# Feed-forward with a three-tap convolution: the middle tap goes to PSUM, the left tap is added from there, the right tap is made by GpSimd, and two small PSUM tiles share a bank

### What does this kernel compute?

```python
def reference(x, ...):
    ...
    x = x + _L0_ffn_ref(_layernorm(x, axis=-1), L0_ffn_w1, L0_ffn_conv_w, L0_ffn_conv_b, L0_ffn_w2)   # the part that changes
    ...

def _L0_ffn_ref(x, w1, conv_w, conv_b, w2):
    def act_quant(x):
        scale = 127.0 / jnp.clip(jnp.max(jnp.abs(x), axis=-1, keepdims=True), 1e-05)
        return jnp.clip(jnp.round(x * scale), -128, 127) / scale
    def weight_quant(w):
        scale = 1.0 / jnp.clip(jnp.mean(jnp.abs(w)), 1e-05)
        return jnp.clip(jnp.round(w * scale), -1, 1) / scale
    def bit_linear(x, w):
        ...
        return jnp.einsum('bsd,hd->bsh', xq, wq)
    def depthwise_conv1d(x_bcl, w, b):      # three taps along the sequence
        y = jax.lax.conv_general_dilated(x_bcl, w, window_strides=(1,), padding=[(1, 1)], ..., feature_group_count=x_bcl.shape[1])
        return y + b[None, :, None]
    h = bit_linear(x, w1)                   # 512 -> 2048
    h = depthwise_conv1d(h.transpose(0, 2, 1), conv_w, conv_b).transpose(0, 2, 1)
    h = jax.nn.silu(h)
    return bit_linear(h, w2)                # 2048 -> 512
```

### Which lines change?

Before, ScalarE made the middle tap into `y` and the right tap into `side`, VectorE added the left tap to `y` in place, and GpSimd added `side`. After it, ScalarE makes the middle tap alone, into one PSUM tile `middle`; VectorE adds the left tap to that and writes `y`; GpSimd makes the right tap into `side` with a multiplication by one column and then adds it. ScalarE writes `middle` again only when VectorE has read it. To free a PSUM bank, the transposes of the front (`front`) and the rows of scales (`scales_bank`) share one, and the two halves of the front are flipped and copied one chunk later. VectorE's scale-down waits for the right addition of four chunks before. GpSimd's iterations are written out one by one instead of in part in a loop.

```diff
--- before.py
+++ after.py
@@ -1449,9 +1449,9 @@
 
         product = [pb(f"product{i}", [P, 512]) for i in range(2)]
         out = [pb(f"out{i}", [P, 512]) for i in range(TPS)]
-        front = pb("front", [P, 2, 512], F16)
-
         scales_bank = pb("scales_bank", [P, 512])
+        front = scales_bank[:, :].bitcast(F16).rearrange("p (i n) -> p i n", i=2)
+        middle = pb("middle", [P, 512])
 
         w2_in = sem("w2_in"); small_in = sem("small_in"); zeroed = sem("zeroed")
         first_summed = sem("first_summed"); half_summed = sem("half_summed"); sums_ready = sem("sums_ready"); weights_made = sem("weights_made")
@@ -1462,7 +1462,7 @@
         front_ready = sem("front_ready"); front_copied = sem("front_copied")
         row_ready = sem("row_ready"); row_copied = sem("row_copied")
         product_ready = sem("product_ready"); scaled_down = sem("scaled_down")
-        taps_made = sem("taps_made"); left_added = sem("left_added"); right_added = sem("right_added")
+        taps_made = sem("taps_made"); side_made = sem("side_made"); left_added = sem("left_added"); right_added = sem("right_added")
         hidden_made = sem("hidden_made")
         tops_made = sem("tops_made"); tops_flipped = sem("tops_flipped"); wide2_made = sem("wide2_made")
         row2_ready = sem("row2_ready"); row2_copied = sem("row2_copied")
@@ -1528,11 +1528,17 @@
                 for j in range(HC):
                     scale_up(j + 2)
                     if has_middle:
+                        pool.wait_ge(scaled_down, HC * b + j + 1)
+                        nc.gpsimd.tensor_scalar(side[:, j % BUF, :], padded[:, j % BUF, 2:S + 2], conv_w[:, j, 2:3],
+                                                None, ALU.mult).then_inc(side_made, 1)
                         pool.wait_ge(left_added, HC * b + j + 1)
+                        pool.wait_ge(side_made, HC * b + j + 1)
                         nc.gpsimd.tensor_tensor(y[:, j % BUF, :], y[:, j % BUF, :], side[:, j % BUF, :], ALU.add
                                                 ).then_inc(right_added, 1)
 
-            iterations(pool, iteration)
+            pool.wait_ge(small_in, 32)
+            for b in range(B + 1):
+                iteration(b, b % 2, b < B, b > 0, b + 1 < B)
 
         @block.tensor
         def _(pe):
@@ -1548,6 +1554,7 @@
             def flip(n, pair):
 
                 pe.wait_ge(rounding, TPS * n + 2 * pair + 2)
+                pe.wait_ge(row_copied, n + 1)
                 at_least(pe, front_copied, TPS // 2 * n + pair)
                 for i in range(2):
                     for k in range(KD):
@@ -1612,8 +1619,8 @@
                         first(b, j + 2, 1 - parity)
                     if has_front and j == 7:
                         scales_row(b + 1)
-                    if has_front and j in (8, 11):
-                        flip(b + 1, j // 11)
+                    if has_front and j in (9, 12):
+                        flip(b + 1, j // 12)
                     second(j - LAG)
                     if not has_back and j < HC:
 
@@ -1625,7 +1632,10 @@
 
                 if has_middle:
                     pe.wait_ge(tops_made, b + 1)
-                    at_least(pe, row_copied, b + 1 + has_front)
+                    if has_front:
+                        pe.wait_ge(front_copied, TPS // 2 * (b + 2))
+                    else:
+                        at_least(pe, row2_copied, b)
                     for i in range(TPS):
                         last = nc.tensor.transpose(scales_bank[:, i * P:(i + 1) * P], tops[:, 0, i * P:(i + 1) * P],
                                                    core.ident[:, :])
@@ -1697,11 +1707,10 @@
             def taps(b, j):
 
                 act.wait_ge(scaled_down, HC * b + j + 1)
-                at_least(act, hidden_made, HC * b + j + 1 - BUF)
-                nc.scalar.activation(y[:, j % BUF, :], padded[:, j % BUF, 1:S + 1], ACT.Identity,
-                                     bias=column(conv_b, j % HC), scale=conv_w[:, j % HC, 1:2])
-                nc.scalar.activation(side[:, j % BUF, :], padded[:, j % BUF, 2:S + 2], ACT.Copy,
-                                     scale=conv_w[:, j % HC, 2:3]).then_inc(taps_made, 1)
+                at_least(act, left_added, HC * b + j)
+                nc.scalar.activation(middle[:, :], padded[:, j % BUF, 1:S + 1], ACT.Identity,
+                                     bias=column(conv_b, j % HC), scale=conv_w[:, j % HC, 1:2]
+                                     ).then_inc(taps_made, 1)
 
             taps(0, 0)
 
@@ -1739,8 +1748,8 @@
                                 to_whole(b + 1, 2 * j - 7)
                             elif j == 8:
                                 copy_row(b + 1, 1 - parity)
-                            elif j in (9, 12):
-                                copy_front(b + 1, j // 12, 1 - parity)
+                            elif j in (10, 13):
+                                copy_front(b + 1, j // 13, 1 - parity)
                     silu(HC - 1)
                 if not has_back:
                     act.wait_ge(columns_ready, 1)
@@ -1795,8 +1804,7 @@
 
             def scale_down(b, j, parity):
                 dve.wait_ge(product_ready, HC * b + j + 1)
-                at_least(dve, taps_made, HC * b + j + 1 - BUF)
-                at_least(dve, left_added, HC * b + j + 1 - BUF)
+                at_least(dve, right_added, HC * b + j + 1 - BUF)
                 nc.vector.tensor_tensor(padded[:, j % BUF, 1:S + 1], product[j % 2][:, :], down_row[:, parity, :],
                                         ALU.mult).then_inc(scaled_down, 1)
 
@@ -1829,8 +1837,9 @@
                         scale_down(b, j + 2, 1 - parity)
                     if has_middle:
                         dve.wait_ge(taps_made, HC * b + j + 1)
+                        at_least(dve, hidden_made, HC * b + j + 1 - BUF)
                         nc.vector.scalar_tensor_tensor(y[:, j % BUF, :], padded[:, j % BUF, 0:S],
-                                                       conv_w[:, j, 0:1], y[:, j % BUF, :], ALU.mult, ALU.add
+                                                       conv_w[:, j, 0:1], middle[:, :], ALU.mult, ALU.add
                                                        ).then_inc(left_added, 1)
                     for g in range(len(GROUPS) - 2):
                         if has_middle and j == GROUPS[g][1] + 2:
```

### What does the profiler show before the change?

How to read it: one execution, slowest core, us unless ns; L and a number is a source line. 1 busy time by engine, 2 the same in 40 slices (tenths; PEclk the granted TensorE clock), 3 DMA queues, 4 the chain that set the end, 5 groups by cost and what they waited for, 6 DMA issues and landing times. The chain is left out here.

```text
span 2777.7 us, 43447 instructions
## 1 busy us (share of the span) xinstructions
PE 2369.4 (85%) x14611; PEld 1235.9 (44%) x14791; DVE 1542.1 (56%) x2416; ACT 1036.8 (37%) x1682; POOL 1093.7 (39%) x936
## 2 busy tenths in 40 slices
PE   8799965566666589999999689999999999999991
PEld 5466642222222255555555334444444444444440
DVE  4688879899998556665666742222223222322226
ACT  2355547778887444544455311111111111111110
POOL 0144422677777411233334672042246510561205
PEclk9799986888899789999999789999999999999995
DMA  6400013334444800011011264344355533554527
GB/s 240 138 2 2 2 62 125 125 125 164 168 166 172 300 6 10 11 40 41 36 41 62 107 165 108 64 123 104 89 138 155 133 93 79 148 147 102 138 63 268
DMA packets 340546, 295.99 MB, mean 107 GB/s; under 512 B 249077, under 2 KB 252149, under 8 KB 339909
## 3 DMA queue, kind: packets, MB, share of 16 engines
q1 hardware_dynamic: 317381, 214.58, 26.6%
q0 software_dynamic: 23040, 79.72, 9.0%
HBM read 101.77 MB, written 136.64 MB: 86 GB/s over the span
## 5 line engine op out<-in xcount | busy, mean ns | idle before, releaser
L2145 PE MATMUL e_gate_up<-weights,keys 128*128 x3337 | 745.3, 380 | 20.3 <-issue 16.6
L2209 DVE TENSOR_TENSOR e_mid<-e_gate,e_gate_up 128x512 f32<-128x512 f32 x142 | 97.7, 688 | 764.2 <-ACT e_gate L2184 764.2
L2145 PEld LDWEIGHTS e_gate_up<-weights,keys 128*128 128x128 bf16 x3408 | 334.0, 98 | 419.9 <-issue 19.4
L2158 PE MATMUL e_out<-weights,e_mid_t 128*128 x1668 | 377.5, 379 | 3.5 <-ACT e_y_rows L2192 0.9
L2184 ACT ACTIVATE e_gate<-e_gate_up 128x512 f32<-128x512 f32 x142 | 84.8, 597 | 640.9 <-PE e_gate_up L2145 640.9
L2158 PEld LDWEIGHTS e_out<-weights,e_mid_t 128*128 128x128 bf16 x1704 | 166.7, 98 | 203.2 <-issue 3.7
L1601 PE MATMUL f_out<-f_w,hidden 128*128 128x512 f16 x512 | 141.2, 402 | 100.0 <-ACT hidden L1720 99.4
L860 POOL TENSOR_TENSOR a_e<-a_e,a_total 128x616 f32<-128x616 f32 x64 | 76.5, 1215 | 377.4 <-DVE a_total L1221 377.3
L1532 POOL TENSOR_TENSOR f_shared<-f_shared 128x512 f32<-128x512 f32 x128 | 180.1, 1408 | 100.3 <-DVE f_shared L1832 100.3
L1521 POOL TENSOR_TENSOR hidden<-hidden,f_up_row 128x512 f32<-128x512 f32 x128 | 179.4, 1412 | 86.6 <-ACT f_up_row L1752 86.6
L2043 POOL TENSOR_TENSOR e_token<-e_token 1x1 f32<-1x1 f32 x6 | 1.1, 183 | 506.2 <-PE e_out L2158 506.2
(11 more groups left out here) (295 smaller groups left out, 3854.4 us busy)
## 6 DMA issues: line engine op xcount, KB each, us to landing
sorted_x<-f_zero_row SPq DMA_DIRECT2D x8, 8448.0 KB, 24.3
raw_weights<-in_w POOLq DMA_DIRECT2D x88, 512.0 KB, 4.3
sorted_y<-f_zero_row SPq DMA_DIRECT2D x1, 18176.0 KB, 72.1
sorted_y<-e_y_rows SPq DMA_DIRECT2D x71, 256.0 KB
x<-in_x SPq DMA_DIRECT2D x4, 2048.0 KB, 20.9
out<-x SPq DMA_DIRECT2D x32, 256.0 KB
hidden<-in_w_t SPq DMA_DIRECT2D x1, 4096.0 KB, 18.0
f_shared<-in_w_t SPq DMA_DIRECT2D x1, 4096.0 KB, 13.6
```

The costliest lines, as they stand in the source:

```text
L2145: last = nc.tensor.matmul(gate_up[half][:, part, :], x_t[:, u, a, k, :], plan.weights13[:, bass.ds(expert % 2, 1), b, k, col:col + 512], s ...
L2158: last = nc.tensor.matmul(out[:, :], mid_t[:, u, j // (MC // 2), a, j % (MC // 2), :], plan.weights2[:, bass.ds(expert % 2, 1), b, j, :], ...
L2209: nc.vector.tensor_tensor(mid[:, half, :], gate[:, half, :], gate_up[half][:, 1, :], ALU.mult).then_inc(mid_made, 1)
```

### What were the times without the change?

| | before |
|---|---|
| time, median of 3 (lowest to highest) | 2756.41 us (2753.48 to 2756.77) |
| span of the profiled execution | 2777.7 us |
| feed-forward part in the span | about 400 to 940 us |
| one middle iteration, 611.7 to 673.2 us | 61.5 us |
| in it: VectorE busy / ScalarE / GpSimd / TensorE | 56.07 / 49.34 / 44.49 / 38.71 us |
| in it: the reduction over 5 chunks (L1817) at 658.52 us | 4.63 us |
| from the start of the reduction over chunks 10 to 13 (669.26 us) to GpSimd's first scaling of the next iteration (681.66 us) | 12.4 us |

### What did the forecast say?

GpSimd's path was put at 61.5 us per middle iteration, leaving nothing to win, with ScalarE's waits for the left tap on top: 6 x 6 us plus about 5 us gave 2756 + 41 = 2797 us, range 2760 to 2835.

### Faster or slower?

Run time went up by 4.8%.

| | before | after |
|---|---|---|
| time, median of 4 (lowest to highest) | 2756.59 us (2753.48 to 2760.99) | 2885.35 us (2880.51 to 2900.18) |
| ratio, 95% interval | | 1.0477 (1.045 to 1.0505) |
| span of the profiled execution | 2777.7 us | 2881.9 us |
| one middle iteration | 61.2 us | 78.4 us |

The change costs 129 us, 4.8%. The period of the iterations is read from ScalarE's copy of the scales at each turn, which is made eight times. The first fence is from the view of that tile in the kernel before, the second from the kernel after; the two times are the starts of the first and the last copy.

What follows compares the result with a forecast made beforehand.

Steps and rivals of the forecast that it cites:

- GpSimd's own work just filling the period it had before: Middle feed-forward iteration: GpSimd's path comes to 61.5 us, so nothing is left to win even without waits.
- ScalarE's waits adding the whole loss: Middle iterations: ScalarE's tap of the next chunk waits for VectorE's left tap, 3 to 10 us more per iteration.
- The left tap would fall from 1.19 to 0.74 us: VectorE's left tap, with the middle tap in PSUM: 1.19 us in the median should become about 0.74 us.
- the slow cases of GpSimd's additions would vanish: GpSimd's additions, slowed by overlap with the left tap: 1.27 us each instead of up to 1.73.
- the 7 us an iteration that were forecast: VectorE in a middle iteration: 16 x 0.45 = 7 us less from faster left taps.
- GpSimd would need 3.15 us a chunk: GpSimd's work on a chunk: 1.27 + 1.27 + 0.61 = 3.15 us where it took 2.8.
- its path from the first scaling through the turn: GpSimd to chunk 13's addition 46.6 us, with semaphores 48; Silu 1 more, tail 12.4: 61.5 us.
- the price of the multiplication by a column: GpSimd's right tap: estimated at about 0.61 us, what its 512-element cast takes.
- ScalarE's wait for the left tap would add 3 to 10 us an iteration: One PSUM buffer for the middle tap delays ScalarE's next tap and everything behind it; charged as 6 x 6 us.
- 41 were charged for all iterations together: Whole feed-forward part: 6 x 6 us plus about 5 us from the first and last iterations, added to 2756 us.
- The first and last iterations were put down for 5 us: First and last feed-forward iterations: about 5 us more together, beside the 6 x 6 us.
- The shared bank and the later front copies: Second front copy, now one chunk later, waits behind ScalarE's tap; part of the 3 to 10 us per iteration.

### Why was the prediction wrong?

The forecast was slower, with GpSimd's own work just filling the period it had before and ScalarE's waits adding the whole loss. Slower was right. The size was not: 2797 us were predicted with a range up to 2835, and 2885 us were measured. In the kernel after, GpSimd sets the pace: 4.20 us a chunk without a wait, 67 us for 16 chunks, and 11 us of waiting for the next scales at the turn of the iteration make 78 us, the whole period. But taking that away doesn't bring the time back. Two causes make up the loss of 129 us, and each alone is nearly or fully enough for it: GpSimd's multiplication by a column (moved alone into the kernel before, it cost 145 us), and the wait of ScalarE for the left tap of the chunk before, which a single PSUM tile for the middle tap forces (added alone to the kernel before, it cost 101 us; everything of the change but GpSimd's multiplication cost 127 us). They overlap, so they don't add.

- The left tap would fall from 1.19 to 0.74 us, and the slow cases of GpSimd's additions would vanish. Right: 0.739 us in the median and 0.749 at most, additions 1.28 us at most. VectorE won the 7 us an iteration that were forecast. It was no longer the engine that mattered.
- GpSimd would need 3.15 us a chunk, and with that its path from the first scaling through the turn would be the 61.5 us of before. Wrong, and the first failed step: the price of the multiplication by a column was taken from a cast of the same size, 0.61 us. It took 1.56 us, 2.6 times that, so a chunk takes 4.2 us and GpSimd runs without a pause. With this price the forecast's own path is 14 x 0.95 = 13.3 us longer, about 75 us before any wait (an estimate). The trace before had no row of such a multiplication on this engine. With a plain copy in its place, which took exactly 0.61 us, the kernel took 2847 us: the wrong price is worth 39 us of the 88 us by which the forecast fell short.
- ScalarE's wait for the left tap would add 3 to 10 us an iteration; 6 us were charged, and for six iterations, though seven have a middle and a back. Mis-sized, and the second failed step: the mechanism was named and is real, but with the multiplication at the price that was forecast, the kernel with the plain copy still had a period of 72.7 us, 11.5 above before, and a first turn 8.6 us later. 7 x 11.5 + 8.6 = 89 us, where 41 were charged for all iterations together. So even at the price that was forecast the time, 2847 us, lies above the range. The forecast followed what stands behind the waiting tap in ScalarE's order, and doesn't name TensorE, which is in the ring: ScalarE's rounding stands behind the waiting tap, the second product behind the rounding, and the first product behind the second in TensorE's order; then VectorE's next left tap waits for that product. With both taps on ScalarE, rounding ahead of the tap gave back 17 of 127 us; how the rest divides between the front copies, Silu and the plain delay of the taps was not measured. Nor did the forecast count that TensorE comes back at a lower clock after such waits: with the wait alone its busy time of an iteration rose from 38.4 to 42.8 us for the same products.
- The first and last iterations were put down for 5 us. In the trace the first turn comes 8.6 us late. The first iteration has no scaling for GpSimd to do, but ScalarE's waits are there too; with both taps on ScalarE and one PSUM tile it comes 14 us late (509.6 against 495.6 us).
- The shared bank and the later front copies: named among the waits, and small: 7.4 us alone.

What stays open: the wait alone cost 101 us and the bank alone 7 us, together 109, while all of the change but GpSimd's multiplication cost 127. Some 12 of the 18 us between come from the seven periods and 6 from ahead of the first turn, by the starts of the copies of the scales; they were not traced to one part. The candidates are that the shared bank and the later front add up with the wait (in that kernel TensorE waited 7.4 us an iteration for the front copies and 5.3 us for the row of scales; with the wait alone 0.7 us and nothing), and that GpSimd's iterations are written out, which was not tried alone. VectorE's scale-down also waits for GpSimd's addition of four chunks before in that kernel, but its trace shows no wait of the scale-down for GpSimd. The 101 and 127 us were measured with the right tap on ScalarE, 0.71 us a chunk that stands in the ring; the full change doesn't have it there, and the 89 us of the kernel with the copy are the nearest measure of the waits in it. A second PSUM tile for the middle tap wasn't tried either: the kernel holds eight already, two of products, four of outputs, the shared one and `middle`.

### What carries over to other kernels?

Price an operation that moves to GpSimd by a row of the same operation on GpSimd; where the trace has none, bound it by the dearest row of that size (here the 1.27 us two-tile addition, still too low), not by the cheapest. When a change replaces several buffers by one, write down the ring that the new wait closes through every engine's program order, TensorE included: here one added semaphore wait cost 101 us with no engine given more to do. And when a new bottleneck explains the whole time, still take it away once: another of nearly the same size can be hidden behind it, as waits that look like slack.

### What did the runs show of the hardware?

- GpSimd on a 128x512 f32 tile, input and output in SBUF: copy 0.61 us, product with a column repeated as a second tensor 1.04 us, sum of two tiles 1.27 us, `tensor_scalar` with a column 1.56 us. The form with the scalar operand is the slowest of the four. The Trainium skill, "GPSIMD Engine Reference", section 4.1 Engine selection, says that one-input operations run at about line rate there and two-input ones about half as fast as on VectorE; the copy agrees (0.61 us, where VectorE's scale-down of a tile of that size takes 0.68), the multiplication by a column does not, and the measurement decides.
- VectorE's left tap and GpSimd's two-tile operations slowed each other when they overlapped and both inputs of the left tap were in SBUF: it took 1.19 us in the median before and 0.74 us with one input in PSUM. Where only the wait was added, both inputs stayed in SBUF, but the two engines overlapped less, and it took 0.75 us in the median and up to 1.63. GpSimd's multiplication took 2.00 us beside a left tap with both inputs in SBUF and 1.56 us beside one with an input in PSUM. The left tap isn't the only instruction that it meets: in the kernel after, one multiplication took 1.81 us, beginning at 758.46 us, 0.03 us after a one-input `tensor_scalar` of VectorE. The Trainium skill, "SBUF — State Buffer", section Who interferes with whom, says that a VectorE instruction with two SBUF inputs contends with a GpSimd instruction that reads SBUF and one with at most one SBUF input, outside the two-port modes, does not; the traces of the left tap agree.
- TensorE came back slow after long waits. In the kernel with the wait alone, four 512-column matmuls at 705.80 us took 1.03 us. After 4.04 us of idle time the next four, at 710.87 us, took 1.89 us, and so did the four behind them; the granted clock there was half. Those at 714.26 us took 1.05 us again, at 0.98 of full speed (PEclk in the rows):

```profile
core 0: us, PE busy (x) PEld busy (x) DVE busy (x) ACT busy (x) POOL busy (x), PEclk, DMA share, GB/s
710.87:712.50 1.63, 1.63 (x4) 0.57 (x5) 0.12 (x1) 1.63 (x3) 1.26 (x1) 0.50 0.00 0
...
714.26:715.30 1.04, 1.04 (x5) 0.31 (x3) 0.82 (x2) 0.00 (x0) 0.00 (x0) 0.98 0.00 0
```

The mean granted clock over the seven periods was 0.88 before, 0.84 with the wait alone and 0.79 with the full change. Half rate and full rate are the two levels, 1.2 and 2.4 GHz, of the Trainium skill, "TensorE: Matmul & The Clock Gate", section What's actually happening.
